# Last step and drain of a fused graph-attention and feed-forward kernel reordered graph by graph, with the last bias added by TensorE

## What was changed

In the last step: group 13's second norm and int8 product come ahead of the scores; the two masked score tiles, their maxima and exponents are made one after the other; the products of exponentials, the fused exponentials and their sums are released graph by graph; the last two feature products (`y` 4 and 6) go behind the attention products, into banks of their own. In the drain: `gt` is made and split in two halves in two banks; bias/0.0002 of the last group, in three bf16 pieces made by GpSimd in steps 3, 5 and 7, is put into the accumulators by TensorE ahead of the int8 product; eight filler products follow it; transposes, copies and stores go graph by graph. In the preparation the first fillers are 5 rather than 10, and one of two ahead of W3 goes. Semaphores of the preparation are merged.

```diff
-        LAST = (1, 3, 5, 7, 0, 2, 4, 6)
         s_bank = ps[:, 3, :]
+        gt_last = [s_bank, gt_bank]
+        Z_LAST = [ring_w[2], ring_w[3], ps[:, 1, :], ps[:, 2, :]]
+        O_LAST = (0, 2, 3, 1)
+        z_banks = [gt_bank, ps[:, 2, :], s_bank, ps[:, 1, :]]
...
+            if is_last(t):
+                return {0: ring_w[0], 2: ring_w[1], 4: s_bank, 6: gt_bank}.get(n, ring_w[n // 2])
+            return ring_w[n % 4]
...
+                for i in (0, 1):
+                    sp.wait_ge(out_done[i], NG - 1)
+                    sp.dma_start(out_dram[NG - 2, :, i], o_t[:, 0, i]).then_inc(stored, 16)
                 for i in range(G):
-                    sp.wait_ge(out_done[i], NG - 1)
-                sp.dma_start(out_dram[NG - 2], o_t[:, 0]).then_inc(stored[0], 16)
-                for i in range(G):
+                    sp.wait_ge(out_done[i], NG if i < 2 else NG - 1)
+                    sp.dma_start(out_dram[NG - 1, :, i], x1[:, 1, i]).then_inc(stored, 16)
+                for i in (2, 3):
                     sp.wait_ge(out_done[i], NG)
-                    sp.dma_start(out_dram[NG - 1, :, i], o_t[:, 1, i]).then_inc(stored[1], 16)
+                    sp.dma_start(out_dram[NG - 2, :, i], o_t[:, 0, i]).then_inc(stored, 16)
...
-                fill(10)
+                fill(ps[:, 7, :], 5)
...
-                        if n == 2 and k == 0:
-                            fill(2)
-                        elif (n, k) != (3, 0):
-                            fill(1)
+                        if (n, k) != (3, 0):
+                            fill(ps[:, 7, :], 1)
...
                 y_unit(t, half, 0)
+                pe.wait_ge(xqt_loaded, landed(t, -1))
+                pe.wait_ge(y_lo_done[5], t + 1)
+                z_unit(0, Z_LAST[0])
+                pe.wait_ge(y_lo_done[7], t + 1)
+                z_unit(1, Z_LAST[1])
                 pe.wait_ge(scores_read, t + 0)
                 scores(t, half)
+                pe.wait_ge(q_lo_done[0], t + 1)
+                pf_t(t)
+                pe.wait_ge(q_lo_done[1], t + 1)
+                z_unit(2, Z_LAST[2])
+                z_unit(3, Z_LAST[3])
                 pe.wait_ge(y_lo_done[3], t + 1)
                 y_unit(t, half, 2)
-                pf_t(t)
-                pe.wait_ge(y_lo_done[5], t + 1)
+                pe.wait_ge(ft_in, landed(t, 0))
+                emptied = {0: (y_lo_done[0], t + 1), 1: (y_lo_done[2], t + 1),
+                           2: (out_done[0], t - 1), 3: (out_done[1], t - 1)}
+                for n in O_LAST[0:3]:
+                    pe.wait_ge(*emptied[n])
+                    product(ring_w[n][:, 0:D], o_pairs(half, n)[0], closes=False)
+                pe.wait_ge(gt_lo_done, t + 0)
+                for n in O_LAST[0:3]:
+                    product(ring_w[n][:, 0:D], o_pairs(half, n)[1], opens=False).then_inc(o_ps[n], 1)
+                pe.wait_ge(*emptied[O_LAST[3]])
...
-                    if n == 2:
-                        z_at(2, ps[:, 1, :])
-                        z_at(3, ps[:, 2, :])
...
                 for i in range(G):
                     rows = slice(P * i, P * (i + 1))
...
-                    mm = product(gt_bank[:, rows], [
+                    mm = product(gt_last[i // 2][:, rows], [
                         (f_hl[:, 0, i, :], pt_hl[:, 0, i, :]), (f_hl[:, 0, i, :], pt_hl[:, 1, i, :]),
                         (f_hl[:, 1, i, :], pt_hl[:, 0, i, :])])
-                mm.then_inc(gt_ps, 1)
+                    if i % 2:
+                        mm.then_inc(gt_ps, 1)
+                o_first(2)
+                pe.wait_ge(x1_done[3], t1 - 1)
+                o_first(3)
                 for n in range(G):
-                    pe.wait_ge(x1_done[n], t1 - 1)
-                    product(ring_w[n][:, 0:D], o_pairs(0, n)[0], closes=False)
-                pe.wait_ge(gt_lo_done, t1 + 0)
+                    pe.wait_ge(gt_lo_done, t1 + n // 2)
+                    product(ring_w[n][:, 0:D], o_pairs(0, n)[1], opens=False).then_inc(o_ps[n], 1)
+                pe.wait_ge(bias_split, 6)
                 for n in range(G):
-                    product(ring_w[n][:, 0:D], o_pairs(0, n)[1], opens=False).then_inc(o_ps[n], 1)
-
-                def last_z(n, bank):
+                    pe.wait_ge(x1_done[n], t1 + 0)
+                    product(ring_w[n][:, 0:D], [(ones[:], bias_hml[:, k, :]) for k in range(3)], closes=False)
+                fill(z_banks[0], 8)
+
+                def last_q(n):
+                    pe.wait_ge(xq_done, (t1 + 0) + max(0, n - 1))
+                    turn(lambda i: xq_last[:, n, P * i:P * (i + 1)], turned_q[n], C, identb)
+
+                last_q(0)
+                last_q(1)
+                pe.wait_ge(out_done[2], t1 - 2)
+                last_q(2)
+                last_q(3)
+                def last_z(n):
                     pe.wait_ge(turned_done, 3 + n)
-                    product(bank[:, 0:D], [(xqt_last[:, n, k, :], wq[:, k, :]) for k in range(C)]
+                    product(ring_w[n][:, 0:D], [(xqt_last[:, n, k, :], wq[:, k, :]) for k in range(C)], opens=False
                             ).then_inc(z_ps[n], 1)
 
-                def last_q(h):
-                    pe.wait_ge(xq_done, t2 - 1 + h)
-                    turn(lambda i: xq_last[:, 2 * h + i // C, P * (i % C):P * (i % C + 1)], turned_q[h], 2 * C, identb)
-
-                last_q(0)
                 pe.wait_ge(xqt_loaded, landed(t1, -1))
-                z_unit(0, gt_bank)
-                z_unit(1, s_bank)
-                for n in (2, 3):
-                    pe.wait_ge(x1_done[n - 2], t1 + 0)
-                    z_unit(n, ring_w[n - 2])
-                for n in (0, 1):
-                    pe.wait_ge(x1_done[2 + n], t1 + 0)
-                    last_z(n, ring_w[2 + n])
-                last_q(1)
-                for n in (2, 3):
-                    pe.wait_ge(out_done[n - 2], t1 - 1)
-                    last_z(n, (gt_bank, s_bank)[n - 2])
+                pe.wait_ge(out_done[3], t1 - 2)
+                z_unit(0, z_banks[0])
+                z_unit(1, z_banks[1])
+                for n in range(G):
+                    last_z(n)
+                z_unit(2, z_banks[2])
+                z_unit(3, z_banks[3])
...
+                act.wait_ge(scores_read, t1 + 0)
+                act.wait_ge(u_done, t1 - 1)
+                act.wait_ge(rsum2_done, t1 - 1)
+                for i in range(G):
+                    nc.scalar.activation(ex[:, DIA, i], masked[:, DIA, i], ACT.Exp, bias=ebias[:, DIA, i:i + 1],
+                                         scale=k_att[:], accum_out=esum[:, DIA, i:i + 1]).then_inc(ex_done[DIA], 1)
+                y_high(t, half, 2)
+                act.wait_ge(rr_done, t1 + 0)
+                act.wait_ge(f2_done, t1 - 1)
+                for i in range(G):
+                    act.wait_ge(u_done, t1 + i)
+                    nc.scalar.activation(fexp[:, i], u[:, i], ACT.Exp, scale=rr[:, i:i + 1]).then_inc(fexp_done, 1)
...
+            def last_masked(kind):
+
+                if kind == DIA:
+                    dve.wait_ge(s_ps, NG)
+                    dve.wait_ge(ex_done[DIA], NG - 1)
+                    dve.wait_ge(ex_done[NOSELF], NG - 1)
+                sc = s_bank.rearrange("p (g m) -> p g m", g=G)
+                nc.vector.tensor_tensor(masked[:, kind], sc, bound[:, kind], ALU.min).then_inc(both_masked, 1)
+
+            def last_maxima(kind, count):
+
+                dve.wait_ge(both_masked, count)
+                nc.vector.tensor_reduce(mx_last[:, kind], masked[:, kind], AX.X, ALU.max).then_inc(mx_done, 1)
...
+            def last_sums(t1):
+
+                dve.wait_ge(ex_done[DIA], t1 + (G - 1))
+                dve.wait_ge(ex_done[PRIOR], t1 + 0)
+                dve.wait_ge(fexp_done, t1 - 1)
+                nc.vector.reciprocal(rsum[:, DIA], esum[:, DIA])
+                nc.vector.reciprocal(rsum[:, PRIOR], esum[:, PRIOR]).then_inc(rsum2_done, 1)
+                dve.wait_ge(rsum2_done, t1 + 0)
+                nc.vector.tensor_tensor(rr[:], rsum[:, DIA], rsum[:, PRIOR], ALU.mult).then_inc(rr_done, 1)
+
+            def last_fusion(t1, prev):
+
+                dve.wait_ge(fn_done, t1 - 1)
+                dve.wait_ge(pbias_done, t1 + 0)
+                for i in range(G):
+                    dve.wait_ge(fexp_done, t1 + i)
+                    ins = nc.vector.scalar_tensor_tensor(f2[:, i], keep0[:, prev, i], allm[:, i:i + 1],
+                                                         fexp[:, i], ALU.max, ALU.mult,
+                                                         accum_out=fsum[:, i:i + 1])
+                ins.then_inc(f2_done, 1)
...
-                y_low(t, half, LAST[2])
+                quantise_all(t)
                 fusion(t, 1 - half)
                 fusion_sum(t)
-                y_low(t, half, LAST[3])
                 p_low(t)
...
+                y_low(t, half, 0)
+                dve.wait_ge(added[half], slot_count(t, half, -4))
```

(223 more changed lines are left out.)

133 lines of the change are left out of this document (53 added, 80 removed).

## The computation

```python
att = jnp.einsum('bnd,bmd->bnm', q, k) / 28.0          # q = x W1^T + b1, k = x W2^T + b2
dia_att = softmax(jnp.where(mask0, NEG, att))
prior_att = softmax(jnp.where(mask0, NEG, 2.0 * sec + 4.0 * sen))
fusion_att = softmax(jnp.where(mask0, NEG, dia_att * prior_att))
g_x1 = jnp.einsum('bnm,bmd->bnd', fusion_att, x) @ W3.T + b3
no_self_att = softmax(jnp.where(mask1, NEG, att))
g_x2 = jnp.einsum('bnm,bmd->bnd', no_self_att, g_x1) @ W4.T + b4
# x = x + (g_x1 + g_x2); then, on layernorm(x):
x_int8 = jnp.clip(jnp.round(x_flat / ACT_SCALE), -128, 127).astype(jnp.int8)
out = x + jnp.matmul(x_int8, weight_t).astype(jnp.float32) * EFF_SCALE + bias
```

## Baseline

| | |
|---|---|
| median of 3 runs | 468.43 us (467.05 to 469.16) |
| profiled execution, its own time | 466.38 us |
| its span | 464.4 us |
| TensorE busy | 447.4 us (96%) |
| VectorE, ScalarE, GpSimd busy | 418.7, 355.4, 240.1 us |
| TensorE's share of the chain that ended last | 72% |

### One profiled run, no edit

The page is one execution under the profiler, slowest core; times in us unless marked ns, Lnnn a source line. Parts: engine busy times, 40 slices in busy tenths (PEclk is TensorE's granted clock), DMA queues, the critical chain, the costliest instruction groups (busy, mean ns, idle before and its releaser), DMA issues.

```text
span 464.4 us, 9583 instructions
## 1 busy us (share of the span) xinstructions
PE 447.4 (96%) x3058; PEld 271.8 (59%) x3058; DVE 418.7 (90%) x1024; ACT 355.4 (77%) x876; POOL 240.1 (52%) x409
## 2 busy tenths in 40 slices
PE   9999999999999999999999999999999999998846
PEld 7555565555656565565656565565656565565523
DVE  2898898999999999999999999999999999888975
ACT  4676959697887969697887969697887969667752
POOL 0548358563637474563637473563637474542445
PEclk9999999999999999999999999999999999999997
DMA  8916366686896869686786969797886969443163
GB/s 276 286 36 199 85 137 126 129 191 131 184 180 143 182 169 203 141 178 125 177 185 142 176 175 196 124 199 131 186 176 144 179 168 138 80 68 44 37 103 136
DMA packets 140724, 70.44 MB, mean 152 GB/s; under 512 B 107001, under 2 KB 140674, under 8 KB 140674
## 3 DMA queue, kind: packets, MB, share of 16 engines
q1 hardware_dynamic: 133264, 58.82, 56.0%
q0 software_dynamic: 7392, 11.01, 15.6%
q10 hardware_dynamic: 18, 0.00, 0.0%
HBM read 19.88 MB, written 23.59 MB: 94 GB/s over the span
## 4 chain that ended last, share of the span: by engine, by line
PE 72%; DVE 10%; issue 7%; ACT 5%; POOL 3%; POOLq 0%; DVEq 0%; ACTq 0%
PE ps L591 71%; ACT ex L923 2%; DVE st L1169 2%; DVE y_lo L1294 1%; DVE q_lo L1318 1%; DVE xl L1187 1%; POOL rs L1711 1%; POOL u L1743 1%; DVE yw_lo L1247 1%; ACT ps L947 1%; ACT w_in L987 1%; ACT x L947 0%; DVE f L1398 0%; DVE x L1307 0%; ACT y_hi L918 0%
## 5 line engine op out<-in xcount | busy, mean ns | idle before, releaser
L591 PE MATMUL ps<-yw_hi,xt_hi 128*128 128x385 f16 (+1 forms) x384 | 125.2, 326 | 0.5 <-ACT b3w L861 0.5
L591 PE MATMUL ps<-yw_hi,xt_lo 128*128 128x385 f16 (+1 forms) x384 | 125.0, 325 | 0.0
L591 PE MATMUL ps<-yw_lo,xt_hi 128*128 128x385 f16 (+1 forms) x384 | 124.9, 325 | 0.0
L923 ACT ACTIVATE ex<-masked,ebias,k_att 128x128 f32<-128x128 f32 x192 | 92.0, 482 | 7.8 <-DVE ebias L1350 4.0
L1294 DVE TENSOR_TENSOR y_lo<-ps,y_hi 128x385 f16<-128x385 f32 (+1 forms) x128 | 67.1, 545 | 5.7 <-ACT y_hi L918 3.6
L918 ACT ACTIVATE y_hi<-ps 128x385 f16<-128x385 f32 (+1 forms) x128 | 57.8, 479 | 10.1 <-PE ps L591 10.0
L1846 POOL TENSOR_TENSOR x_t<-x_t,b 128x384 f32<-128x384 f32 x64 | 61.9, 1002 | 0.0
L1743 POOL TENSOR_TENSOR u<-ex 128x128 f32<-128x128 f32 x64 | 27.0, 447 | 67.1 <-ACT ex L923 67.1
L965 ACT ACTIVATE q_hi<-ps,c_s 128x512 f16<-128x512 f32 x48 | 32.9, 686 | 34.8 <-PE ps L591 34.8
L591 PE MATMUL ps<-xt_lo,a_hi 128*128 128x512 f16 x144 | 54.6, 379 | 0.0
L591 PE MATMUL ps<-xt_hi,a_lo 128*128 128x512 f16 x144 | 54.6, 379 | 0.0
(11 more groups left out here) (160 smaller groups left out, 1035.4 us busy)
## 6 DMA issues: line engine op xcount, KB each, us to landing
x_t<-x SPq DMA_DIRECT2D x16, 768.0 KB, 6.6
out<-brow SPq DMA_DIRECT2D x14, 768.0 KB, 4.5
out<-w_in POOLq DMA_DIRECT2D x14, 768.0 KB, 7.2
adj_t<-adj SPq DMA_DIRECT2D x16, 256.0 KB, 3.2
w_in<-L_gnn_W SPq DMA_DIRECT2D x6, 192.0 KB, 4.1
w_in<-L_gnn_W SPq DMA_DIRECT2D x2, 576.0 KB, 8.0
out<-w_in SPq DMA_DIRECT2D x1, 768.0 KB, 3.6
out<-w_in SPq DMA_DIRECT2D x4, 192.0 KB, 2.9
```

Of the source, the lines that this page charges most:

```text
L591: mm = pe.matmul(acc, st, mv, start=(opens and n == 0), stop=(closes and n == len(pairs) - 1))
L923: ins = nc.scalar.activation(ex[:, kind, i], masked[:, kind, i], ACT.Exp, bias=ebias[:, kind, i:i + 1], scale=k_att[:], accum_out=esum[:, ...
```

## Expected

The bound was taken to be a serial chain through VectorE, ScalarE, GpSimd and TensorE behind the last scores, not TensorE's throughput. Gains 0.7 + 1.3 + 0.3 + 0.7 + 2.0 = 5.0 us, less 0.5, gave 4.5: 463.9 us, between 461.8 and 466.8.

## Timing with the edit

The kernel now needs 1.3% less time.

The changed kernel took 462.73 us (median of 4 runs, 461.94 to 463.12), the kernel before 468.8 us in the same comparison: a ratio of 0.9873 (95% interval 0.9839 to 0.9906), 6.1 us faster. The forecast was 463.9.

What follows compares the result with a forecast made beforehand.

Steps and rivals of the forecast that it cites:

- One masking fewer ahead of the exponentials, 0.7 us: Behind the last scores: the second masking, 0.68 us, no longer stands ahead of the first exponentials.
- Products of exponentials hidden, 1.3 us: Behind the last scores: three of four products of exponentials, about 1.3 of 1.70 us, hide behind the exponentials.
- Residual rows moved away from the low part of p, 0.3 us: Two residual rows leave the low part of p; moved feature products may hold TensorE, so about 0.3 us counted.
- Halves of `gt`, 0.7 us: In the drain: gt in halves, and attention products made while the copies run, should give about 0.7 us.
- About 2 us from a full clock at the last int8 products: Bias products and fillers in the idle stretch ahead of the int8 products keep 2.4 GHz, saving about 2 us.
- GpSimd's bias additions gate the last outputs: Ahead of the int8 products: GpSimd's 5.90 us with bias additions gates the last outputs; its removal overlaps the clock's gain.
- New waits of one engine on another, 0.5 us: Deduction of 0.5 us from the summed gain of 5.0 us, for engines newly waiting on each other.
- The tail from the last outputs to the end stays: From the last outputs (461.57) to the end: 2.8 us stays, as the stores must still drain.
- The feared loss in the preparation: With fillers halved TensorE idles before the first weights, the clock stays low, 6.07 us of products take 12.1; about 470 us.

## Afterwards

### Why the prediction was right

Forecast were 463.9 us and a gain of 4.5; measured are 462.73 and 6.1. The change is faster for two reasons that runs bear out. The runs had a plain copy in place of each DMA transpose, and with that in both kernels the whole gain was 6.4 us (469.0 to 462.58). First, the serial chain behind the last scores is shorter: the products of exponentials, the fused exponentials and their sums are released graph by graph, and with that alone undone the changed kernel was 2.0 us slower (464.58 against 462.58). Second, TensorE is better filled in the drain. In the kernel before its granted clock fell to 0.50, the 1.2 GHz level, in the middle of the drain in most executions; with fillers in those gaps alone it was 1.9 us faster (467.08 against 469.0), and in the traces of the changed kernel, whose gaps there are 0.23 and 0.28 us in place of 1.28 and 0.52, the clock stayed at 1.00. These two are 3.9 of the 6.4 us; what the rest divides into (one mask ahead of the other, `gt` in halves, the bias on TensorE, transposes and stores by graph) was not tried one by one.

The sum was made from a trace without that fall of the clock. Nine of 31 timed executions of the kernel before were of that kind (466.4 to 467.3 us, median 466.97; the others 468.2 to 470.4), and against them the gain is 4.2 us, close to the 4.5. The other 1.9 of the 6.1 us had no term in the sum. That the 4.5 fits is in part luck: single terms were off by more, and their errors offset each other.

- **One masking fewer ahead of the exponentials, 0.7 us:** right. From the start of the first masking to the end of the first exponents' terms it took 2.54 us before (427.83 to 430.37) and 1.93 after (427.47 to 429.40), 0.6 us less.
- **Products of exponentials hidden, 1.3 us:** right. From the exponents' terms to the last product it took 3.87 us before and 2.58 after, 1.29 us less.
- **Residual rows moved away from the low part of p, 0.3 us:** too small; the lead grew by 0.8 us there (2.26 to 3.03). The sums wait for one graph at a time too, which the sum left out.
- **Halves of `gt`, 0.7 us:** 0.4 us in the traces (3.03 to 3.43 at the residual rows), where no clock fell in either kernel.
- **About 2 us from a full clock at the last int8 products:** the size came out, the reason only by half. From the first of these 24 products to the last output it took 8.3 us before and 6.2 after. Of the products 16 ran at half speed, in whole or in part, before and 10 after; without pauses the 24 took 0.85 us less. The other 1.2 us is a pause that the prediction did not see: before, the last two graphs' blocks were turned behind 18 products (458.61), and the last six waited for ScalarE's copies until 459.77; now they are turned ahead of all. And without the eight fillers the changed kernel was only 0.7 us slower.
- **GpSimd's bias additions gate the last outputs:** not so in the trace of before. They ended at 459.02; the row of the last outputs (460.53) was released by TensorE's last products. Only an earlier row of outputs (455.12) had waited for them, 0.97 us.
- **New waits of one engine on another, 0.5 us:** mis-sized most. The lead of 3.43 us at the residual rows of group 15 was 0.80 at the first int8 product, since that product is of group 14 and waited for that group's norm, clamp and 3.68 us of DMA, to 452.41. That second chain was only 0.9 us ahead at its statistics (442.92, before 443.83); GpSimd's bias additions, ahead of its coefficients, held it by at most 0.7 us. This is read from the rows; another order was not tried, and at the last outputs the lead was 2.9 us again.
- **The tail from the last outputs to the end stays:** right, 2.8 us before and 2.6 after.
- **What the sum had not at all:** the fall of the clock in the drain's middle, told above. From trace to trace the gain was only 3.1 us of span, since the pair joins the shortest execution of the kernel before (466.38 us) with the longest of the changed one (463.12).
- **The feared loss in the preparation** did not come. With five fillers fewer the first transposes were slower (0.85 us for three of them, before 0.49, though the granted clock reads 1.00 in both), but the products of 6.07 us kept their length, and with the fillers put back the time was 463.28, not faster.

The clock's two levels are seen in the starts of 384-column products: 0.32 us apart while the clock was 0.50, 0.16 at 1.00. The Trainium skill, page "TensorE: Matmul & The Clock Gate", section "What's actually happening", has the clock follow how busy the array has lately been. The traces here agree: the clock fell behind a drain of short bursts (0.61 us of work between gaps of 1.29 and 0.52 us) in most executions, judged by their mean clock, and once the gaps were filled none of ten executions had the lower mean clock.

### What to carry to other kernels

Where the last iteration of a pipeline becomes a serial chain, release work piece by piece at every hand-over between engines: here three such hand-overs together were worth 2.0 us at the end. Before a sum is made from one trace, hold its time and mean clock against the timed runs: a profiled execution 2.4 us below the median (466.38 against 468.8) hid a cost that most runs pay. And when a chain is shortened, look for the next one beside it: here the other group's norm was hardly sooner than before, and the first int8 product came 0.8 us sooner where the chain made shorter was 3.4 us ahead. Last, turn the blocks that the last products need before those products are queued: a pause of 1.2 us at the very end went that way (read from the rows, not tried alone).

### What the runs showed of the hardware

With the same work on TensorE in the same order, the granted clock fell in the middle of the drain in one execution (441 to 448 us, with copies for the DMA transposes; behind idle gaps of 1.29 and 0.52 us with 0.61 us of work between) and stayed at 1.00 until 451 in another with gaps of 1.28 and 0.52. The unaltered kernel's timed executions show the same two kinds, nine of 31 with a mean clock of 0.992 or 0.993, 22 with 0.987 to 0.989. Filling those gaps kept it at 1.00 up to 448 us in the profiled execution, and all ten timed ones then had a mean clock of 0.993 or more. A copy of 384 KB in blocks of 256 bytes took as long to land as the DMA transpose of the same bytes (3.5 against 3.7 us).
